# Value copies on ScalarE's queue, loads and set-up in another order, small operations folded, and new turns, in a four-layer gated cross-attention kernel

### What is the reference?

```python
x = x + tanh(g_xattn[0]) * _L0_xattn_ref(ctx, ln(x), ...)   # masked cross-attention, 8 heads, biases in K, V, Q, out
x = x + tanh(g_ffn[0])   * _L0_ffn_ref(ln(x), ...)          # 2 layers: token shift, l2-normed q and k, rotary,
                                                            # causal local attention, layer norm, gated GELU
x = x + tanh(g_xattn[1]) * _L1_xattn_ref(ln(x), ctx, ...)   # rms norm, W_in, pooled patches
x = x + tanh(g_ffn[1])   * _L1_ffn_ref(ln(x), ...)          # top-2 of 8 low-rank experts
x = x + tanh(g_xattn[2]) * _L2_xattn_ref(ctx, ln(x), ...)   # attention over ctx as keys and values
x = x + tanh(g_ffn[2])   * _L2_ffn_ref(ln(x), ...)          # ternary weights, 8-bit activations, GELU
x = x + tanh(g_xattn[3]) * _L3_xattn_ref(ln(x), ctx, ...)   # 16 heads, own and ctx keys
x = x + tanh(g_ffn[3])   * _L3_ffn_ref(ln(x), ...)          # ternary, depthwise convolution of 3 taps, SiLU

def layer_of_L0_ffn(x):                                     # the part with the merged biases
    x = x + local_attention(shift_token(x)) @ wo
    h = (shift_token(x) - mu) / sqrt(var + 1e-05) * lg + lb
    a, g = split(h @ w1 + b1)
    return x + (a * gelu(g)) @ w2 + b2
```

### Which lines change?

- The value copies of the first attention (`l0a_dup`) are issued by ScalarE, right behind the operation that makes the values; those of the other two stages stay on SyncE.
- `w_qkv0` and `turning` go out in SyncE's first batch; the rest of the loads is reordered, and so is ScalarE's small batch. The rounding of the biases and their way through DRAM stands between the loads.
- ScalarE does the gates' tanh ahead of the mask copy.
- One-time set-up of VectorE: the three-way split of the first two biases is gone (their product is a float32 one on a single row); the rotary tables come earlier, the ternary steps later.
- Epsilon is not added by an instruction any more: a third group of statistics, written once, brings it into the variance. The floor under the q and k norms is a reduction over pairs that hold the floor.
- The hidden biases `b_1` go into PSUM by products with bias rows ahead of the hidden products (6 for each tile and layer), so that GELU and gating are one instruction each instead of three.
- New `ORDER` on all five engines, new `BANK_TABLE`, new `WARM_TABLE`, which has 256 products on zeros instead of 199.

```diff
@@ stage lists and orders (BANK_TABLE, WARM_TABLE and the other lists likewise)
...
     "act": """
-        l0a_vs l0a_ht l0a_exp l0a_pts l0a_ots l0f0_hs l0f0_sq l0f0_vs l0f0_ln l0f0_norm l0f0_qts l0f0_exp l0f0_pts l0f0_ots
+        l0a_vs l0a_dup l0a_ht l0a_exp l0a_pts l0a_ots l0f0_hs l0f0_sq l0f0_vs l0f0_ln l0f0_norm l0f0_qts
...
     "prep": """
-        split masked biases lens_f search count plug centred steps turn0 turn1 ends clipped0 clipped1 clipped2 clipped3
+        masked biases turn0 turn1 lens_f search count plug ends centred steps clipped0 clipped1 clipped2
+        clipped3
         """.split(),
...
     "pe": """
-        0.112223103103201.2103.2113..03223031011222330301102231312021031310230203210120320101321230213002303
+        .00110201312023021030321201123203123301122303311022.10310.20.3100231.2312032031230203130323130231221
...
     "act": """
-        ..011220331C21020..A..133230112112321302.233031C.002B013122031300230D11202103.123B211100322200AD3301
+        ..000111203220133012231023031021110102303222331A203101BCD3220..13..32BCD03A0212301.3..03302001233232
...
     "dve": """
-        .22230032111.130.0213023110130022..11.3322.111...130320221..2.03303023.13.10102221333200031122033112
+        313010200.1.1203001221312002230030310122..1112221233033030311102221333201.01223..1010...33002201.303
...
     "sp": """
-        .1.......2....03312..0...0132120310230123
+        0........1....23.02.13.201330211230
...
-        FIRST = ("w_src", "ctx_t0", "xin0", "w_first", "ctx_t1", "ctx_t2")
-        BESIDE = ("mask_all", "mask_f", "narrow", "first_bias", "xin1", "mask_i", "bias")
+        FIRST = ("w_src", "ctx_t0", "xin0", "w_first", "ctx_t1", "ctx_t2", "w_qkv0", "turning")
+        BESIDE = ("mask_all", "narrow", "first_bias", "xin1", "mask_f", "mask_i", "bias")
         CTX_OF = ("ctx_t0", "ctx_t1", "ctx_t2", "ctx_t2")
-        REST = ("turning", "w_qkv0", "w_o", "w_10", "w_2", "ctx", "lens", "tern", "w_qkv1", "w_11", "w_ends", "experts", "taps",
+        REST = ("w_o", "w_10", "w_2", "lens", "ctx", "w_qkv1", "w_11", "w_ends", "experts", "tern", "taps",
                 "b_t1", "w_third")
...
@@ sync: chain
-                yield from other_half("l0a", v_pair[:, s, :, :, 0:16])
...
@@ scalar: chain
                 n.then_inc(*done("l0a_vs"))
+                yield "l0a_dup"
+                tile("l0a_vs")
+                values = v_pair[:, s, :, :, 0:16]
+                act.dma_start(values[64:128, 1, 1::2], values[0:64, 0, 1::2]).then_inc(signal(f"l0a_dup{s}"), 16)
+                act.dma_start(values[0:64, 1, 0::2], values[64:128, 0, 0::2]).then_inc(signal(f"l0a_dup{s}"), 16)
+                act.sem_inc(*done("l0a_dup"))
...
@@ gpsimd: inv_std
-                    tile(f"{n}_eps")
+                    tile(f"{n}_var")
...
-                    tt(rstd[:, s:s + 1], rstd[:, s:s + 1], minus_half[:, 0:1], ALU.pow).then_inc(*done(f"{n}_rstd"))
+                    tt(rstd[:, s:s + 1], mv[:, s, 1:2], minus_half[:, 0:1], ALU.pow).then_inc(*done(f"{n}_rstd"))
...
@@ scalar: layer
-                    for c in range(FFC):
-                        n_op = a.activation(wide_b[:, s, c * P:c * P + P], ps(f"{n}_hid", BANK + c * P, P), ACT.Gelu,
-                                            bias=b_1[:, L, 1, c:c + 1])
-                    n_op.then_inc(*done(f"{n}_bent"))
+                    a.activation(wide_b[:, s, 0:FFC * P], ps(f"{n}_hid", BANK, FFC * P), ACT.Gelu
+                                 ).then_inc(*done(f"{n}_bent"))
...
@@ vector: ahead of the turns
+            v.memset(den_and_least[:, :, :, 1], 1e-24)
+            v.memset(stats[:, :, 12:14], 0.0)
+            v.memset(stats[:, :, 14:15], D * LN_EPS)
+            v.memset(stats_sum[:, :, 6:8], 0.0)
+            v.memset(stats_sum[:, :, 8:9], D * LN_EPS * LN_EPS / (1.0 + LN_EPS))
...
@@ vector: prepare
-                yield "split"
...
-                for k in range(2):
-                    v.tensor_copy(split, first_bias[:])
-                    v.drain()
-                    stt(first_bias[:], split, less[0:3, k:k + 1], first_bias[:], ALU.mult, ALU.add)
-                    v.drain()
-                v.tensor_copy(split, first_bias[:])
-                ready("split")
...
@@ vector: statistics
-                    v.bn_stats(stats[:, s, 0, :], x[:, s, :] if of is None else of).then_inc(*done(f"{n}_st"))
+                    sums = stats_sum[:, s] if n == "l1a" else stats[:, s, 6:15]
+                    v.bn_stats(sums[:, 0:6], x[:, s, :] if of is None else of).then_inc(*done(f"{n}_st"))
...
-                    v.bn_aggr(mv[:, s, :], stats[:, s, 0, :]).then_inc(*done(f"{n}_var"))
-
-                def above_zero(n, eps=LN_EPS):
-
-                    yield f"{n}_eps"
-                    tile(f"{n}_var")
-                    ts(rstd[:, s:s + 1], mv[:, s, 1:2], eps, None, ALU.add).then_inc(*done(f"{n}_eps"))
+                    v.bn_aggr(mv[:, s, :], sums).then_inc(*done(f"{n}_var"))
...
@@ vector: layer
-                    ts(den[:, s, :], den[:, s, :], 1e-24, None, ALU.max).then_inc(*done(f"{n}_floor"))
+                    v.tensor_reduce(den[:, s, :], den_and_least[:, s], AX.X, ALU.max).then_inc(*done(f"{n}_floor"))
...
-                    for c in range(FFC):
-                        part = slice(c * P, c * P + P)
-                        m = stt(wide_a[:, s, part], ps(f"{n}_hid", c * P, P), b_1[:, L, 0, c:c + 1],
-                                wide_b[:, s, part], ALU.add, ALU.mult)
-                    m.then_inc(*done(f"{n}_gated"))
+                    tt(wide_a[:, s, 0:FFC * P], ps(f"{n}_hid", 0, FFC * P), wide_b[:, s, 0:FFC * P], ALU.mult
+                       ).then_inc(*done(f"{n}_gated"))
...
@@ tensor: layer
                     take(f"{n}_hid")
...
+                    for half in (1, 0):
+                        for c in range(FFC):
+                            mm(ps(f"{n}_hid", half * BANK + c * P, P), bias_rows(f"w1{L}", P, (half * FFC + c) * P),
+                               row_sel[:], start=(c == 0), stop=False)
...
                             m = mm(ps(f"{n}_hid", half * BANK + c * P, P), w_1[:, L, half, c, :], ht[:, s, :],
-                                   start=True, stop=True)
+                                   start=False, stop=(c == FFC - 1))
...
@@ tensor: l0a_kv (l0a_out likewise)
-                mm(ps("l0a_kv", 0, D), row_sel[:], bias_rows("v"), start=False, stop=True).then_inc(*done("l0a_kv"))
+                mm(ps("l0a_kv", 0, D), ones[0:1, :], first_bias[0:1, 0:D], start=False, stop=True).then_inc(*done("l0a_kv"))
```

More of the change, by code:

```diff
@@ L138 @@
+        00231320113120110231231120031321023100
         """,
     "dve": """
[L140 to L143 removed]
@@ L221 @@
[L221 to L224, removed]
+masks 2222 1 mask_rep
+cum 3333 1 search
+plugs 2222 1 plug
+means 2222 1 centred
+ternary_all 4444 1 steps
+l0a_kv 4717 1 l0a_k
+l0a_yt 2361 1 l0a_ht
+l0a_q 4301 1 l0a_qs
+l0a_sc 5444 2 l0a_sub
+l0a_pt 2207 1 l0a_pts
+l0a_pv 6622 2 l0a_o
+l0a_ot 7456 1 l0a_ots
+l0a_out 0632 1 l0a_x
+l0f0_yt 1745 1 l0f0_hs
+l0f0_qk 0602 2 l0f0_turned
+l0f0_v 5240 1 l0f0_vs
+l0f0_qkt 6520 2 l0f0_qts
+l0f0_sc 0466 2 l0f0_sub
@@ new lines @@
+l0f0_pt 4206 1 l0f0_pts
+l0f0_pv 4610 2 l0f0_o
+l0f0_ot 5025 1 l0f0_ots
+l0f0_wo 3336 1 l0f0_y1
+l0f0_sh 5637 1 l0f0_y
+l0f0_lt 4422 1 l0f0_lts
+l0f0_hid 0406 2 l0f0_gated
+l0f0_out 6121 1 l0f0_x
+l0f1_yt 3443 1 l0f1_hs
+l0f1_qk 4426 2 l0f1_turned
+l0f1_v 2105 1 l0f1_vs
+l0f1_qkt 6606 2 l0f1_qts
+l0f1_sc 6632 2 l0f1_sub
+l0f1_pt 6240 1 l0f1_pts
+l0f1_pv 2520 2 l0f1_o
+l0f1_ot 0301 1 l0f1_ots
+l0f1_wo 4035 1 l0f1_y1
+l0f1_sh 4325 1 l0f1_y
+l0f1_lt 3640 1 l0f1_lts
+l0f1_hid 6440 2 l0f1_gated
+l0f1_out 3411 1 l0f1_x
@@ new lines @@
+l1a_yt 2435 1 l1a_ht
+l1a_out 7672 1 l1a_x
+l1f_yt 3430 1 l1f_ht
+l1f_lg 1252 1 l1f_o
+l1f_ot 0774 1 l1f_ots
+l1f_out 3477 1 l1f_x
+l2a_yt 7201 1 l2a_ht
+l2a_sc 3155 2 l2a_sub
+l2a_pt 7541 1 l2a_pts
+l2a_pv 7141 1 l2a_o
+l2f_qt 5765 1 l2f_qts
+l2f_hid 5700 1 l2f_pre
+l2g_qt 2431 1 l2g_qts
+l2g_out 1035 1 l2g_x
+l3a_yt 6274 1 l3a_ht
+l3a_qkv 1444 2 l3a_part l3a_vs
+l3a0_sc 0641 2 l3a0_sub
+l3a1_sc 4466 2 l3a1_sub
+l3a0_pt 2006 2 l3a0_pts
+l3a0_pv 2513 1 l3a0_os
+l3a1_pt 2240 2 l3a1_pts
+l3a1_pv 7270 1 l3a1_os
@@ L225 @@
+l3a_tt 6124 1 l3a_o
+l3a_ot 6301 1 l3a_ots
+l3a_out 7045 1 l3a_x
+l3f_qt 3161 1 l3f_qts
+l3f_hid 5447 1 l3f_act
+l3g_qt 7234 1 l3g_qts
+l3g_out 4400 1 l3f_x
 """
 WARM_TABLE = """
[L230 to L264, removed]
+l0a_kv 5 9 0 0
+l0a_yt 9 0 0 0
+l0a_q 0 0 2 0
+l0a_ot 0 0 0 2
+l0f0_yt 0 0 2 2
+l0f0_qk 0 0 13 0
+l0f0_v 0 0 3 6
+l0f0_qkt 0 0 0 2
+l0f0_sc 0 1 8 0
+l0f0_pv 4 0 0 0
+l0f0_sh 5 0 0 0
+l0f0_lt 0 0 1 0
+l0f1_v 0 4 7 4
+l0f1_qkt 0 4 6 5
+l0f1_sh 2 0 0 0
@@ L265 @@
+l0f1_lt 1 0 0 1
+l1a_yt 0 0 0 2
+l1f_lg 0 0 1 0
+l1f_out 7 0 0 0
+l2a_yt 0 0 16 0
+l2f_qt 0 0 4 0
+l2f_hid 0 0 18 8
+l2g_qt 0 0 0 7
+l2g_out 0 3 0 3
+l3a_yt 0 8 6 0
+l3a_qkv 0 0 4 0
+l3a0_sc 0 0 0 15
+l3a1_sc 0 0 6 0
+l3a0_pt 0 0 5 0
+l3a0_pv 0 3 0 0
+l3a1_pt 0 0 0 1
+l3a1_pv 0 2 0 0
```

(58 more changed lines are left out.)

189 lines of the change are left out of this document (49 added, 140 removed).

### What does the profiler show before the change?

The page is one execution under the profiler, slowest core; times in us unless marked ns, Lnnn a source line. Parts: engine busy times, 40 slices in busy tenths (PEclk is TensorE's granted clock), DMA queues, the critical chain, the costliest instruction groups (busy, mean ns, idle before and its releaser), DMA issues.

```text
span 237.3 us, 5749 instructions; the slowest of 8 cores (231.1 to 237.3 us)
## 1 busy us (share of the span) xinstructions
PE 199.1 (84%) x2159; PEld 141.8 (60%) x2159; DVE 184.7 (78%) x564; ACT 129.3 (54%) x278; POOL 87.3 (37%) x161
## 2 busy tenths in 40 slices
PE   8589849898657898989779999777777899899994
PEld 6277537654346798843658898645445657575343
DVE  1662635789999677599977778999998997984873
ACT  2033146345665655767446374437677787784274
POOL 2269300646768413468695122330233110011200
PEclk9857988999999999999999999999997999999999
DMA  5409994000074000000200003500037300000001
GB/s 131 129 6 233 287 313 138 0 3 1 18 187 112 3 3 0 0 3 14 62 14 4 3 3 91 182 0 4 0 91 176 91 0 4 3 3 0 0 3 44
DMA packets 18602, 13.99 MB, mean 59 GB/s; under 512 B 12228, under 2 KB 16011, under 8 KB 18447
## 3 DMA queue, kind: packets, MB, share of 16 engines
q1 hardware_dynamic: 17871, 13.40, 21.2%
q10 hardware_dynamic: 704, 0.24, 0.6%
HBM read 12.18 MB, written 0.27 MB: 52 GB/s over the span
## 4 chain that ended last, share of the span: by engine, by line
PE 48%; DVE 34%; issue 7%; ACT 7%; DMA 2%; ACTq 0%; DVEq 0%
PE ps_all L1515 7%; PE ps_all L1852 5%; PE ps_all L1495 5%; PE ps_all L1659 4%; DVE wide_b L1245 4%; DVE den L1231 4%; PE ps_all L1641 3%; DVE mx L1177 3%; DVE den L1235 3%; PE ps_all L1564 3%; PE ps_all L1507 2%; DMA narrow<-in_narrow 2%; PE ps_all L1803 2%; DVE wide_b L1180 2%; PE ps_all L1668 2%
## 5 line engine op out<-in xcount | busy, mean ns | idle before, releaser
L612 POOL TENSOR_TENSOR rstd<-rstd,minus_half 128x1 f32<-128x1 f32 x40 | 22.3, 559 | 69.6 <-DVE rstd L1155 69.1
L1495 PE MATMUL ps_all<-still 128*128 128x256 bf16 x199 | 34.5, 302 | 3.8 <-POOL still L615 1.1
L1495 PEld LDWEIGHTS ps_all<-still 128*128 128x128 bf16 x199 | 20.8, 109 | 16.2 <-issue 4.7
L1177 DVE TENSOR_REDUCE mx<-ps_all 128x8 f32<-128x512 f32 (+1 forms) x24 | 20.6, 863 | 6.8 <-PE ps_all L1552 3.7
L612 POOL TENSOR_TENSOR wide_a<-wide_a,wide_b 128x512 f32<-128x512 f32 x16 | 22.3, 1411 | 8.2 <-DVE wide_b L1245 8.2
L859 ACT COPY wide_a<-ps_all 128x512 f32<-128x512 f32 (+1 forms) x24 | 17.0, 726 | 11.6 <-PE ps_all L1515 9.7
L1515 PE MATMUL ps_all<-ident,wide_b 128*128 128x128 f32 x128 | 18.9, 281 | 1.8 <-ACT wide_b L875 1.4
L875 ACT ACTIVATE wide_b<-wide_b 128x512 f32<-128x512 f32 (+1 forms) x20 | 14.3, 716 | 8.7 <-DVE wide_b L1180 8.6
L859 ACT COPY wide_c<-ps_all 128x128 f32<-128x128 f32 (+2 forms) x24 | 11.7, 495 | 11.2 <-PE ps_all L1515 7.3
L1591 PE MATMUL ps_all<-w_qkv,qt 128*128 128x512 f32 x32 | 15.4, 604 | 2.5 <-ACT qt L883 1.9
L1515 PEld LDWEIGHTS ps_all<-ident,wide_b 128*128 128x128 f32 x128 | 14.2, 143 | 3.7 <-DVE wide_b L1180 1.1
(11 more groups left out here) (247 smaller groups left out, 517.4 us busy)
## 6 DMA issues: line engine op xcount, KB each, us to landing
w_qkv<-in_w_qkv SPq DMA_DIRECT2D x2, 768.0 KB, 10.6
w<-in_w SPq DMA_DIRECT2D x3, 384.0 KB, 10.8
raw<-in_tern SPq DMA_DIRECT2D x1, 1024.0 KB, 13.2
wide_c<-wide_c SPq DMA_DIRECT2D x16, 64.0 KB, 2.2
wide_a<-in_k SPq DMA_DIRECT2D x4, 256.0 KB, 2.8
wide_a<-in_k SPq DMA_DIRECT2D x8, 128.0 KB, 3.2
v_pad<-in_v SPq DMA_DIRECT2D x8, 128.0 KB, 3.4
conv_rep<-in_conv_w SPq DMA_DIRECT2D x1, 768.0 KB, 5.6
```

Of the source, the lines that this page charges most:

```text
L612: return gp.tensor_tensor(o, a, b, op)
L1177: v.tensor_reduce(most, of, AX.X, ALU.max).then_inc(*done(f"{n}_max"))
L1495: mm(ps_all[:, bank, 0:STILL], still[:, 0:P], still[:], start=True, stop=True)
```

### How fast was the old version?

| | before |
|---|---|
| median of 3 runs, us | 242.26 (240.7 to 243.4) |
| profiled execution, us | 239.03 |
| its span on the slowest core, us | 237.3 (cores 231.1 to 237.3) |
| PE busy, us | 199.1 (84%), 2159 matmuls, 199 of them on zeros |
| PEld busy, us | 141.8 (60%) |
| DVE busy, us | 184.7 (78%), 564 instructions |
| ACT busy, us | 129.3 (54%), 278 |
| POOL busy, us | 87.3 (37%), 161 |
| chain that ended last | PE 48%, DVE 34%, issue 7%, ACT 7%, DMA 2% |

### What was expected?

VectorE was taken to bound the kernel from about 45 us on, after a start slowed by two waits. From 242.3 us, 9 for the start and 5 for VectorE's work gave 228.3; predicted 228 us, between 219 and 238.

### What happened to the run time?

The kernel now needs 3.5% less time.

The changed kernel is faster: changed over before is 0.9653 [0.9561, 0.9746]. With a median of 241.91 us for the kernel before in the same comparison, that is about 233.5 us, 8.4 us less.

The account below looks back on a forecast made before the run.

Parts of the forecast that it names:

- The prediction's cause of the slow start: First attention: SyncE waits before the first value copy until 14.09 us, crowding later loads; VectorE stands 4.01 us for of_tile.
- The first step: Start of the kernel: taking the value copies off SyncE, as part of the 9 us expected from the start.
- The step about the set-up put behind the attention's work: Start of the kernel: set-up needing late loads goes behind attention work, as part of the 9 us expected there.
- The size of the start: From 20 to 40 us VectorE idles 10.7 us; 9 us of the start's idle time was expected to go.
- 5 of the 8.2 us: VectorE: 5.8 us from epsilon additions and 2.4 from gating saved; 5 counted, as TensorE waits share the second half's path.
- an operation of like size: VectorE's floor under the q and k norms: as a reduction it was to cost about the same, so no gain counted.
- The estimate of 550 ns: VectorE's gating: each of 8 instructions of three times the width takes about 550 ns, saving 2.4 us.
- charging nothing for the 48 bias products: TensorE: the 48 added bias products were meant to fall into its idle time, at no charge.
- 9 and 5 us: Gains taken off 242.3 us: 9 from idle time at the start, 5 from work removed from VectorE.
- Products on zeros: no charge: TensorE: 57 more products on zeros were meant to fall into its idle time, at no charge.
- The other side that was named: Fixed orders: two or three waits from turns put too early, plus TensorE's added products, give 247 us; slower by over 1%: 0.07.

### Why the kernel got faster, and by less than predicted

**The main cause: a new order of turns and loads ends the first attention 12.7 us earlier** (its last update of x starts at 34.8 us on the median core, 47.5 before). Only kernels with the new turns and their order of loads show it: with the epsilon and bias folds undone the first attention still ended at 36.9 us, and with the value copies given back to SyncE at 36.8; the kernel before, given the folds alone, ended it at 47.0, and with the copies alone moved to ScalarE at 46.4. In the new order the rest of the loads leaves SyncE behind the first copy of the next stage, at 37 us and later on the slowest core, and the one-time set-up that needs those loads stands behind the attention's work. So the first attention meets little traffic: on the slowest core, from 20 to 40 us, DMA is at 0.05 and 0.08 (0.98 and 0.85 before), the value copies land in 2.2 us (5.2 before), the granted clock is 1.00 (0.98 and 0.83 before), and VectorE works 16.9 of the 20 us (9.3 before). Traffic by itself looks like the smaller part: with eight pieces of loads put ahead again the first attention ended at 38.4 us, and on cores with a granted clock of 1.00 only 1 to 2 us later than without them.

**A part of the 12.7 us goes with TensorE's clock, for which the prediction had no term.** From 10 to 20 us the granted clock was 0.50 to 0.75 on every core before, and 1.00 on five cores of the changed kernel; in the 5 us ahead of that TensorE was busy 1.1 to 2.6 us before and 3.7 to 5.0 us after the change. In the changed kernel those five cores ended the first attention at 33.4 to 35.0 us, and the one with 0.55, whose products took 421 ns instead of 310, at 41.2. Before, two cores with products of 421 ns ended it at 48.9 and 49.4. By an estimate from these pairs, 7.7 and 8.2 us apart, the order is worth some 8 us at the same clock, and the clock goes with the other 4 to 5 on the median core; these are cores of one profiled execution each, and why the clock stayed up was not tried. The number of products on zeros is not the reason: the stages of the first attention have 27 of them, and had 79.

What in the order makes the 8 us is argued and not shown, as no kernel took one piece away alone. The chain that ended last, on core 7 of the kernel before, has these pieces among others:

```profile
28.88 4.01 issue
...
38.43 1.23 ACT w_conv L812 x4
```

TensorE stood 4.01 us while VectorE waited for the load of of_tile, a table of 256 KB; set-up stood on the chain from 38.43 to 41.28 us on ScalarE and from 43.00 to 45.15 on VectorE; and products on zeros took 7.2 us of the chain up to 48 us. In the changed kernel's chain (core 4) no set-up stands between 11 us and the end of the first attention, and products on zeros take 1.6 us there.

**The prediction's cause of the slow start was wrong.** It named two waits, SyncE standing before the first value copy and VectorE waiting 4.01 us for a load of 256 KB, and put the gain down to taking the copies off SyncE, the first loads in one batch and the set-up moved behind. The first step is the one that failed. With only the copies moved to ScalarE both waits went, and the kernel took 0.9966 [0.9926, 1.0006] of the time before: all loads then left at once, the copies took 11.4 us to land among them, and VectorE waited 4.43 us for values from ScalarE and 2.64 us for TensorE instead. In the changed kernel with the copies put back on SyncE, the time was 0.9619 [0.9525, 0.9714], no worse than the changed kernel's 0.9653. Taking SyncE's wait away let the loads loose on the copies, which had landed after 5.2 us while SyncE's waits kept some of the loads back. The step about the set-up put behind the attention's work is in keeping with the runs: with the copies alone moved, set-up still stood on the chain at 38.5 to 41.4 and 43.1 to 45.3 us, as before. It was not tried alone. The Trainium skill, "DMA: Bandwidth & Descriptors", section "Issuing engines are not separate DMA queues", says that transfers started by different engines run on the same 16 DMA engines and interleave there, so that a second issuer saves sequencer time only. The traces agree: the same copies from the same engine landed after 11.4 us beside the loads and after 2.2 us without them.

**The size of the start was too small.** The prediction took 9 of the 10.7 us that VectorE idled from 20 to 40 us. On the slowest cores 7.6 of these went; the median core won 12.7 us, as the gain reaches back before 20 us.

**The folds: the sum came near, with one term left out.** The prediction counted 5 of the 8.2 us that epsilon and gating take off VectorE, and took the floor for an operation of like size before and after. It is not: the floor took 829 ns on average, 1.22 us where it followed the norms' reduction directly, and takes 183 ns as a reduction over pairs, 5.1 us less in all. So the folds alone, in the old turns, took 10.4 us off VectorE and 3.1 us of GELU off ScalarE. They gave 0.9841 [0.9753, 0.9930], 3.9 us, nearly all in the hidden layers, where the floor had held 6.4 us of the chain; that the floor is the largest part of this gain is likely and was not tried. In the new turns, without the folds of epsilon and biases, the layers and the rest are 3.7 and 1.9 us longer. The estimate of 550 ns for a gating of three times the width held: 552 ns. Nothing speaks against charging nothing for the 48 bias products: 219 ns each, and with all folds the layers got shorter.

**The step that was missing: what the new order costs behind the start.** 9 and 5 us were added as if all that followed stayed. It did not. With all folds in both, the hidden layers take 98.1 us in the old turns and 101.2 in the new ones, the rest 83.7 and 85.2: 4.6 us of the 12.7 are paid back. In the changed kernel the folds make up for the layers' loss, which is why these take 101.2 us, as before. The set-up that was moved is at work in that stretch: on the slowest core VectorE did most of it between 53 and 79 us, where it came at 32 to 49 us before; it is likely a part of the layers' loss, but it was not tried by itself. What lengthens the rest, far behind, stays open.

**And the slowest core got less than the others.** In the profiled execution the loads that were held back come late for it. On that core SyncE issued them from 37 us on, ScalarE waited 3.75 us for one of them that took 11.81 us on the chain that ended last, the granted clock fell to 0.86 and VectorE worked 4.92 us from 50 to 60 us, and its layers took 110.2 us where the median core took 101.2. Its span is 5.1 us below that of the slowest core before, while the median core's fell by 10.8. With the loads put earlier this went (no core's layers took over 105.1 us), but the start lost 3.6 us, and the time was 0.9651: one loss for the other.

In sum, the median core's last update of x comes 10.7 us earlier: by medians of the three stretches 12.7 us won at the start and 0.3 in the layers, and 1.2 lost in the rest. Of that the measured time, that of the slowest core, shows 8.4 us. The prediction's 14 us had no term for the loss in the later stretches, for the slowest core's or for the clock. Its direction and range held, but that its 9 us lies near what the order gave is luck: it was worked out from two waits that did not make the gain.

**Products on zeros: no charge was in keeping with the runs.** With 229 of the 256 left out the kernel took 0.9772 of the time before, and 0.9653 with them; no gain shows from leaving them out, and that they pay is likely and not shown, as the intervals of the two ([0.9682, 0.9861] and [0.9561, 0.9746]) overlap. From 160 to 200 us the granted clock on the slowest core without them was 0.59 and 0.64, between the level of 1.2 GHz and that of 2.4, where the changed kernel has 1.00 on every core. The Trainium skill, "TensorE: Matmul & The Clock Gate", section "Part 1: The HAM clock gate", says that the clock of TensorE follows how busy the engine has been recently. The trace agrees: from 160 to 180 us TensorE did 85 products in 15.15 us on that core, and 141 in 17.23 us on a core of the changed kernel.

**The other side that was named,** turns put too early with VectorE and TensorE waiting for each other and 247 us, did not come. The losses behind the start may be a weak form of it, and did not outweigh the start.

### What carries over to other kernels?

A wait that holds back loads may be what keeps small copies quick; before it is removed, see in the trace what it lets loose, and give the loads a place in the order where little on the path uses DMA. When a new order shortens one stage, measure the stages behind it by a common mark, such as one update that each tile makes, on every core: a part of the gain may be paid back later (here 4.6 of 12.7 us), and the slowest core alone decides the time. Compare cores at the same clock before a gain is put down to an order. Work taken off a busy engine is worth only a part of its busy time where the chain changes engines (here 3.9 of 10.4 us), and a small operation is to be counted by its measured time and not by its size.

### What did the hardware show that was not expected?

- The same 16 KB copies, issued by ScalarE, landed after 2.2, 8.3 or 11.4 us, according to how many loads were under way; one issue held ScalarE for 2.33 us beside the loads, where the others took 0.60 to 1.20.
- With the copies alone moved to ScalarE and all loads under way, TensorE's granted clock was 0.68 from 20 to 30 us on the slowest core, with 50 products in 7.69 us; in the changed kernel it was 1.00 with 157 products in 9.82 us, with fewer products on zeros in the first attention (27 for 79).
- Cores of one kernel ended the same stage 8 us apart (33.4 and 41.2 us in the changed one), with the same products at 312 and 421 ns. On one core of each of two other kernels with the new turns the granted clock read 1.00 from 10 to 30 us while these products took 420 ns and the stage ended at 40.6 and 41.1 us, so the products' own time is the safer sign.
- The floor, an operation of VectorE on 128x16 elements in place, took 1.22 us right behind the reduction whose result it used, and 0.16 to 0.17 us with another operation between; a reduction over pairs in the same place took 0.19.
- An aggregate of statistics costs 189 ns with a third, constant group and 177 without, which makes an addition of 147 ns needless.
- A gating of 128x384 took 552 ns where three of 128x128 took 344 each, and a GELU of that width 490 ns where three took 365 each.
